# Three of ten groups scaled on VectorE, the tree in two parts, and copies of g first in the tail

### What is the reference?

```python
for idx, s in enumerate([128, 128, 128]):
    w = weights[idx].reshape(39, fk, s)
    out = jnp.einsum('bid,bjd,ijs->bsd', x0, xk, w) + biases[idx][None, :, None]
    outs.append(out)
    xk = out
z = jnp.sum(jnp.concatenate(outs[1:], axis=1), axis=-1)
h = jnp.concatenate([z, dense_ctx], axis=1)
h = jnp.maximum(h @ W_top1 + b_top1, 0.0)
h = jnp.maximum(h @ W_top2 + b_top2, 0.0)
y = h @ W_top3
```

### Which lines change?

VectorE scales groups 3, 6 and 9 (onto what ScalarE left of groups 0, 5 and 8) instead of 4 and 9 (onto 2 and 7); ScalarE keeps seven groups. `m` has 28 leaves instead of 32, and the bias `b1` is an operand of its own, added where group 9 has one field more than group 8. The first addition of the tree is 512 elements wide instead of 1024; the first two additions stand behind the scaling of group 3 and the other three behind that of group 6. The products for layer 0 and the diagonal stand at other places of VectorE's order. The two accumulating DMAs wait for other groups. In the tail ScalarE's four copies of g stand ahead of the waits for the MLP's loads.

```diff
--- before.py
+++ after.py
@@ -39,18 +39,18 @@
 
 GROUPS = 10
 FIELDS = [range(4 * n, 4 * n + 4) for n in range(8)] + [range(32, 35), range(35, 39)]
-DVE_GROUPS = (4, 9)
-ACT_GROUPS = (0, 1, 2, 3, 5, 6, 7, 8)
+DVE_GROUPS = (3, 6, 9)
+ACT_GROUPS = (0, 1, 2, 4, 5, 7, 8)
 BANKS = 5
-RING = BANKS - 1
 NA, ND = len(ACT_GROUPS), len(DVE_GROUPS)
 SLOTS = QBLOCKS * GROUPS
 
 
 
-LEAVES = 32
+
+LEAVES = 28
 STEPS = 5
-ONTO = {4: 2, 9: 7}
+ONTO = {3: 0, 6: 5, 9: 8}
 STORED = 16 * PARTS
 
 
@@ -61,8 +61,9 @@
 LAYER2_AT = {20 + n: range(2 * n, min(2 * n + 2, F)) for n in range(20)}
 
 
-def leaf(i):
-    return i if i < 16 else i - 4
+def leaf(n, k):
+
+    return 4 * ACT_GROUPS.index(n) + k
 
 
 def bass_dlrm_cin_tower(nc, t):
@@ -100,6 +101,7 @@
         vh = sb("vh", [P, 2, QPOINTS], F32R)
         vl = sb("vl", [P, 2, QPOINTS], F32R)
         m = sb("m", [P, 2, LEAVES, S])
+        b1 = sb("b1", [P, S])
         y = sb("y", [P, QBLOCKS, S])
         g = sb("g", [P, FX, SEGB])
         z1 = sb("z1", [P, BATCH])
@@ -299,17 +301,18 @@
             def add_low(q, c):
 
                 b = q * QBLOCKS + c
-                pool.wait_ge(act_scaled, b * NA + ACT_GROUPS.index(3) + 1 + RING)
-                pool.wait_ge(dve_scaled, b * ND + 1 + 1)
+                pool.wait_ge(act_scaled, (b + 1) * NA + ACT_GROUPS.index(4) + 1)
+                pool.wait_ge(dve_scaled, (b + 1) * ND + DVE_GROUPS.index(3) + 1)
                 pool.sem_inc(additions_begun, 1)
                 pool.dma_start(m[:, c % 2, 0:8, :], m[:, c % 2, 8:16, :], accum_op=ALU.add).then_inc(low_added[c], 16)
 
             def add_mid(q, c):
 
                 b = q * QBLOCKS + c
-                pool.wait_ge(act_scaled, b * NA + ACT_GROUPS.index(6) + 1 + RING)
+                pool.wait_ge(act_scaled, (b + 1) * NA + ACT_GROUPS.index(7) + 1)
+                pool.wait_ge(dve_scaled, (b + 1) * ND + DVE_GROUPS.index(6) + 1)
                 pool.sem_inc(additions_begun, 1)
-                pool.dma_start(m[:, c % 2, 16:20, :], m[:, c % 2, 20:24, :], accum_op=ALU.add).then_inc(mid_added[c], 16)
+                pool.dma_start(m[:, c % 2, 20:24, :], m[:, c % 2, 16:20, :], accum_op=ALU.add).then_inc(mid_added[c], 16)
 
             def quad(q, par, before, looks=True):
 
@@ -365,10 +368,11 @@
                 if c == 0 and n == 0:
                     pe.wait_ge(vh_ready, q + 1)
                     pe.wait_ge(vl_ready, q + 1)
-                if n in DVE_GROUPS:
-                    pe.wait_ge(dve_scaled, b * ND + DVE_GROUPS.index(n) + 1)
+                occupant, since = (n - BANKS, b + 1) if n >= BANKS else (n + GROUPS - BANKS, b)
+                if occupant in DVE_GROUPS:
+                    pe.wait_ge(dve_scaled, since * ND + DVE_GROUPS.index(occupant) + 1)
                 else:
-                    pe.wait_ge(act_scaled, b * NA + ACT_GROUPS.index(n) + 1)
+                    pe.wait_ge(act_scaled, since * NA + ACT_GROUPS.index(occupant) + 1)
                 pts = slice(c * P, (c + 1) * P)
                 cols = slice(FIELDS[n][0] * S, (FIELDS[n][-1] + 1) * S)
                 out = pt[:, n % BANKS, 0:len(FIELDS[n]) * S]
@@ -429,10 +433,10 @@
                     if at in LAYER2_AT and seg is not None and par == 0:
                         layer2(q, LAYER2_AT[at], q + 2)
 
-            pe.sem_inc(act_scaled, RING)
-            pe.sem_inc(dve_scaled, 1)
-
-            pe.wait_ge(consts_in, 16 * 6)
+            pe.sem_inc(act_scaled, NA)
+            pe.sem_inc(dve_scaled, ND)
+
+            pe.wait_ge(consts_in, 16 * 5)
             pe.wait_ge(w0_ready, 1)
             pe.wait_ge(xrow_in, 16)
             turn_x(0)
@@ -456,7 +460,8 @@
                 gram(q, c)
             layer2(QUADS, range(F))
 
-            pe.wait_ge(act_scaled, QUADS * QBLOCKS * NA + RING)
+            pe.wait_ge(act_scaled, (QUADS * QBLOCKS + 1) * NA)
+            pe.wait_ge(dve_scaled, (QUADS * QBLOCKS + 1) * ND)
             pe.wait_ge(mlp_in, 11 * 16)
             pe.wait_ge(mlp_split, 5)
             hidden1(0)
@@ -488,12 +493,11 @@
             act.dma_start(mask[:], t["mask"]).then_inc(consts_in, 16)
             act.dma_start(b0[:], t["b0"]).then_inc(consts_in, 16)
             act.dma_start(b2[:], t["b2"]).then_inc(consts_in, 16)
-            for half in range(2):
-                act.dma_start(m[:, half, LEAVES - 1, :], t["b1"].partition_broadcast(P)).then_inc(consts_in, 16)
+            act.dma_start(b1[:], t["b1"].partition_broadcast(P)).then_inc(consts_in, 16)
             act.dma_start(w1raw.rearrange("p (i s) -> p i s", s=S),
                           t["w1"].rearrange("(i j) s -> j i s", j=S)).then_inc(w1_in, 16)
 
-            act.wait_ge(consts_in, 16 * 6)
+            act.wait_ge(consts_in, 16 * 5)
             nc.scalar.activation(b2x[:], b2[:], ACT.Copy, scale=float(D)).then_inc(b2_ready, 1)
             act.wait_ge(w1_in, 16)
             nc.scalar.activation(w1h[:], w1raw, ACT.Copy).then_inc(w1h_ready, 1)
@@ -518,7 +522,7 @@
                     act.wait_ge(summed, (b + 1) * STEPS)
                 act.wait_ge(t_ready, b * GROUPS + n + 1)
                 for k, i in enumerate(FIELDS[n]):
-                    ins = nc.scalar.activation(m[:, c % 2, leaf(i), :], pt[:, n % BANKS, k * S:(k + 1) * S], ACT.Copy,
+                    ins = nc.scalar.activation(m[:, c % 2, leaf(n, k), :], pt[:, n % BANKS, k * S:(k + 1) * S], ACT.Copy,
                                                scale=x[:, par, c, i:i + 1])
                 ins.then_inc(act_scaled, 1)
 
@@ -583,13 +587,13 @@
                     cols = slice(half * 512, (half + 1) * 512)
                     nc.scalar.activation(zh[c][:, cols], z[:, cols], ACT.Copy).then_inc(mlp_rounded, 1)
 
+            for c in range(QBLOCKS):
+                keep_g(QUADS - 1, c, SEGQ - 1)
             act.wait_ge(mlp_in, 11 * 16)
             act.wait_ge(t_ready, QUADS * QBLOCKS * GROUPS)
             act.wait_ge(z_kept, SEGMENTS - 1)
             nc.scalar.activation(dense_r, dense.rearrange("p a n -> p (a n)"), ACT.Copy).then_inc(mlp_rounded, 1)
             nc.scalar.activation(wt1d_r, wt1d, ACT.Copy).then_inc(mlp_rounded, 1)
-            for c in range(QBLOCKS):
-                keep_g(QUADS - 1, c, SEGQ - 1)
             nc.scalar.activation(wt1h, wt1, ACT.Copy).then_inc(mlp_rounded, 1)
             round_z(0)
             act.wait_ge(summed, (QUADS * QBLOCKS + 2) * STEPS)
@@ -638,12 +642,13 @@
 
                 b = q * QBLOCKS + c
                 dve.wait_ge(x_ready, q + 1)
-                dve.wait_ge(act_scaled, b * NA + ACT_GROUPS.index(ONTO[n]) + 1 + RING)
+                dve.wait_ge(act_scaled, (b + 1) * NA + ACT_GROUPS.index(ONTO[n]) + 1)
                 dve.wait_ge(t_ready, b * GROUPS + n + 1)
-                for k, (i, onto) in enumerate(zip(FIELDS[n], FIELDS[ONTO[n]])):
-                    mm = m[:, c % 2, leaf(onto), :]
-                    ins = nc.vector.scalar_tensor_tensor(mm, pt[:, n % BANKS, k * S:(k + 1) * S], x[:, par, c, i:i + 1], mm,
-                                                         ALU.mult, ALU.add)
+                for k, i in enumerate(FIELDS[n]):
+                    mm = m[:, c % 2, leaf(ONTO[n], k), :]
+                    onto = mm if k < len(FIELDS[ONTO[n]]) else b1[:]
+                    ins = nc.vector.scalar_tensor_tensor(mm, pt[:, n % BANKS, k * S:(k + 1) * S], x[:, par, c, i:i + 1],
+                                                         onto, ALU.mult, ALU.add)
                 ins.then_inc(dve_scaled, 1)
 
             def add(q, c, step, first=False):
@@ -652,11 +657,11 @@
                 mm = m[:, c % 2, :, :]
                 if step == 0:
                     dve.wait_ge(low_added[c], (q + 1) * 16)
-                    dve.wait_ge(act_scaled, (b + 1) * NA + RING)
-                    dve.wait_ge(dve_scaled, (b + 1) * ND + 1)
+                    dve.wait_ge(act_scaled, (b + 2) * NA)
+                    dve.wait_ge(dve_scaled, (b + 2) * ND)
                 else:
                     dve.wait_ge(summed, (b + 2) * STEPS + step)
-                n, other = ((8, 24), (4, 4), (4, 16), (2, 2), (1, 1))[step]
+                n, other = ((4, 24), (4, 4), (4, 20), (2, 2), (1, 1))[step]
                 if step == 2:
                     dve.wait_ge(mid_added[c], (q + 1) * 16)
                 out = mm[:, 0:n, :]
@@ -681,26 +686,31 @@
 
                 for c in range(QBLOCKS):
                     before = (q, c - 1) if c else (q - 1, QBLOCKS - 1)
+                    if c == 0 and ahead > 0:
+                        product(q + 1, 1 - par, 2)
+                    scale(q, par, c, 3)
+                    if c == 3 and ahead > 0:
+                        split_v(q + 1, 1 - par)
+                    if c > 0 or n > 0:
+                        for step in range(2):
+                            add(*before, step)
+                    scale(q, par, c, 6)
+                    if c > 0 or n > 0:
+                        for step in range(2, STEPS):
```

(18 more changed lines are left out.)

### What does the profiler show before the change?

How to read it: one execution, slowest core, us unless ns; L and a number is a source line. 1 busy time by engine, 2 the same in 40 slices (tenths; PEclk the granted TensorE clock), 3 DMA queues, 4 the chain that set the end, 5 groups by cost and what they waited for, 6 DMA issues and landing times.

```text
span 1320.8 us, 23691 instructions
## 1 busy us (share of the span) xinstructions
PE 1265.5 (96%) x5080; PEld 936.9 (71%) x5080; DVE 913.6 (69%) x1964; ACT 1150.5 (87%) x4193; POOL 662.1 (50%) x643
## 2 busy tenths in 40 slices
PE   1799999999999999999999999999999999999878
PEld 0477777777787777777787777777777777777554
DVE  2388777778647778778746778778746777776720
ACT  1599999999969999999959999999968999999912
POOL 7765555565525556555535655556534556411200
PEclk9899999999999999999999999999999999999979
DMA  6686677676637676676645676676655677665500
GB/s 180 179 188 142 146 157 156 145 154 145 150 69 160 146 157 142 148 159 144 149 98 127 146 157 148 145 157 142 143 118 118 146 152 149 142 136 112 99 23 0
DMA packets 97211, 180.76 MB, mean 137 GB/s; under 512 B 17019, under 2 KB 30096, under 8 KB 97148
## 3 DMA queue, kind: packets, MB, share of 16 engines
q0 software_dynamic: 48128, 103.38, 45.4%
q1 hardware_dynamic: 46632, 73.10, 16.9%
q10 hardware_dynamic: 2388, 3.60, 0.9%
HBM read 74.20 MB, written 5.12 MB: 60 GB/s over the span
## 4 chain that ended last, share of the span: by engine, by line
PE 90%; ACT 3%; DVE 2%; DMA 1%; POOL 1%; issue 1%; SPq 0%; POOLq 0%; DVEq 0%; ACTq 0%
PE pt L375 21%; PE pt L377 21%; PE pt L376 21%; PE pv L359 14%; PE px L396 5%; PE pg L385 5%; ACT m L521 2%; DVE m L667 1%; PE px L351 1%; PE pt L472 1%; DMA m<-m 1%; POOL looked L286 1%; DVE m L645 0%; DMA pairs<-wt_dram 0%; PE pt L409 0%
## 5 line engine op out<-in xcount | busy, mean ns | idle before, releaser
L521 ACT ACTIVATE m<-pt,x 128x128 f32<-128x128 f32 x3968 | 1080.5, 432 | 82.5 <-PE pt L377 59.4
L375 PE MATMUL pt<-w1h,vh 128*128 128x512 f32 (+1 forms) x1280 | 629.8, 492 | 2.7 <-DVE vl L634 1.8
L377 PE MATMUL pt<-w1h,vl 128*128 128x512 f32 (+1 forms) x1280 | 499.5, 390 | 0.0
L376 PE MATMUL pt<-w1l,vh 128*128 128x512 f32 (+1 forms) x1280 | 499.0, 390 | 0.0
L645 DVE SCALAR_TENSOR_TENSOR m<-pt,x,m 128x128 f32<-128x128 f32 x1024 | 288.0, 344 | 287.5 <-PE pt L377 259.2
L286 POOL DMA_INDIRECT looked<-tables_dram,idx_now x330 | 383.0, 1161 | 124.8 <-issue 109.0
L667 DVE TENSOR_TENSOR m<-m 128x512 f32<-128x512 f32 (+2 forms) x512 | 389.7, 761 | 16.7 <-DMA m<-m 3.6
L305 POOL DMA_DIRECT2D m<-m x128 | 124.2, 970 | 407.2 <-DVE m L645 313.0
L375 PEld LDWEIGHTS pt<-w1h,vh 128*128 128x128 f32 x1280 | 241.1, 188 | 109.5 <-issue 52.4
L376 PEld LDWEIGHTS pt<-w1l,vh 128*128 128x128 f32 x1280 | 242.1, 189 | 97.3 <-issue 50.3
L377 PEld LDWEIGHTS pt<-w1h,vl 128*128 128x128 f32 x1280 | 241.0, 188 | 51.9
(11 more groups left out here) (51 smaller groups left out, 225.7 us busy)
## 6 DMA issues: line engine op xcount, KB each, us to landing
m<-m POOLq DMA_DIRECT2D x128, 512.0 KB, 5.2
pairs<-xt_dram SPq DMA_DIRECT2D x224, 234.0 KB
m<-m POOLq DMA_DIRECT2D x128, 256.0 KB, 4.9
fields<-xt_dram SPq DMA_DIRECT2D x32, 234.0 KB
looked<-tables_dram,idx_now POOLq DMA_INDIRECT x330, 4.1
xt_dram<-looked SPq DMA_DIRECT2D x64, 53.6 KB
xrow<-xt_dram SPq DMA_DIRECT2D x32, 78.0 KB
xt_dram<-looked SPq DMA_DIRECT2D x32, 48.8 KB
```

The lines of the kernel that those rows point to most:

```text
L375: pe.matmul(out, vh[:, par, pts], w1h[:, cols], start=True, stop=False)
L376: pe.matmul(out, vh[:, par, pts], w1l[:, cols], start=False, stop=False)
L377: pe.matmul(out, vl[:, par, pts], w1h[:, cols], start=False, stop=True).then_inc(t_ready, 1)
L521: ins = nc.scalar.activation(m[:, c % 2, leaf(i), :], pt[:, n % BANKS, k * S:(k + 1) * S], ACT.Copy, scale=x[:, par, c, i:i + 1])
```

### How long did it take before?

| what | before |
|---|---|
| median of 3 runs | 1324.02 us (1323.71 to 1325.09) |
| profiled execution, its own time | 1322.6 us |
| profiled execution, span of the trace | 1320.8 us |
| TensorE matmuls, busy | 1265.5 us (96%) |
| ScalarE, busy | 1150.5 us (87%) |
| VectorE, busy | 913.6 us (69%) |
| GpSimd, busy | 662.1 us (50%) |
| VectorE additions of the tree, 128x1024, mean of one (200 to 1200 us) | 1214 ns |
| the same, 128x512 | 703 ns |
| the same, 128x256 | 425 ns |

### Did it help?

The edit cost 1.8% of the run time.

The kernel after takes 1348.03 us (median of 4 runs, 1346.13 to 1348.20) against 1324.18 us for the kernel before: a ratio of 1.0176, 95% interval 1.0158 to 1.0194. It is 24 us slower; the forecast was 1311.5 us.

The account below looks back on a forecast made before the run. The prediction took TensorE to bound the steady part, with no change there, and put the gain in the tail and last quad: 1324 less 12.5 is 1311.5 us, range 1307 to 1318.

Parts of the forecast that it names:

- Three runs, the tree and the products still fit a block of some 9.4 us. I expect no change there.: Steady part: VectorE's three scaling runs, tree and products fit each block of some 9.4 us, so no time change.
- The way to slower that was named: Steady part: VectorE frees banks 3, 1, 4 too late, TensorE stalls 0.8 us in 31 quads; 1336 us; slower 0.06.
- In the steady part TensorE sets the pace.: Steady part: TensorE bounds it, waiting 0.2 us in all for ScalarE's pt copy; ScalarE hides behind it.
- The forecast's load on VectorE, some 77 us more: Steady part: one more run of four, 1.12 us, less about 0.5 us for the first addition, over 128 blocks.
- The last quad gets 3 us shorter.: Last quad: four fewer of ScalarE's 31 scalings per block save about 1 us a block, some 3 us in all.
- The copies of g ahead of the loads save the rest of 12.5 us.: Tail: pg products no longer wait for MLP loads; pz products start near 1255.5 instead of 1267.98, 12.5 us with last quad.
- the forecast 1253.5: Tail: last sum near 1253.5 us, after last scaling near 1248 and the second addition by DMA near 1252.
- A shorter pause of TensorE may give back 1 us of clock, or nothing.: Tail, pz products: clock averages 0.75 over their first 6 us; a shorter pause may return 1 us or nothing.

### Why was the prediction wrong?

The main cause of the slowdown: in the last block of a quad, the change moves the first of VectorE's products for layer 0 from ahead of the block's first scaling to behind the whole tree. TensorE needs that product in the next quad right behind the first two groups and waited for it 27 times, 1.03 us each; the last layer-0 product came 34.5 us later than before. With this product alone put back the changed kernel took 1314.78 us instead of 1348.03, and with it alone put late the kernel before took 1362.99 us instead of 1324.52.

- **"Three runs, the tree and the products still fit a block of some 9.4 us. I expect no change there."** This is the step that failed: it put the steady part at nothing, and that part grew by 34.5 us. The fit itself was right: with the product put back, the same work runs, TensorE waits for no layer-0 product after the start, and for banks of pt only 1.4 us in all between 60 and 1205 us. But a sum over a block tells nothing of when each piece is due. The product needed to be done about 5.4 us after the scaling of group 3 began; 5.6 us of other work stood ahead of it (1.05 + 0.67 + 1.48 + 1.04 + 1.38 us, start to start, in the last block of a quad), and it takes 0.68 us itself. The Trainium skill, "Perfetto Trace Analysis", section "Per-engine timelines", calls ScalarE, VectorE and GpSimd strict FIFO; the trace agrees: the product stood behind that 5.6 us of work, although, put ahead of it, it ran without a wait for its own data and TensorE's waits for banks of pt grew by only 0.5 us in all.
- **The way to slower that was named** (the diagonal product or the split of v makes VectorE free the pt banks too late, 0.8 us in each of 31 quads, 25 us in all, 1336 us). The kind was right, a VectorE that is late by about a microsecond in each quad; the object was wrong. Waits for VectorE to free a bank come to 2.6 us in the whole trace; the 34.5 us came from the late product. That this forecast of 1336 us came near the measured 1348 is luck. The split of v does stand in the late run of work, with 0.67 us.
- **"In the steady part TensorE sets the pace."** True of the kernel before and of the changed kernel with the product put back, where some 120 us less busy time on ScalarE gained nothing: the last layer-0 product started at 1211.24 us, against 1210.22 before. In the changed kernel as it stands VectorE set the pace at the start of 27 quads. The forecast's load on VectorE, some 77 us more, was too high: its busy time grew by 56 us.
- **The last quad gets 3 us shorter.** It did not: from the last layer-0 product to the end of the pt matmuls 39.2 us passed, against 39.4 before. ScalarE has less to do, but the trace shows a ring in its place: the scaling of group 6 waits for ScalarE's group 5 (2.01 us at 1258.65), the last three additions stand behind it, and ScalarE's group 0 of the next block waits for the last addition (0.88 us at 1252.96), as it reuses that half of `m`. The trees began at 1255.24 and 1263.52 us, 8.3 apart; before, at 1240.35 and 1248.34, 8.0 apart. That the ring is what holds it was read from the trace and not tried.
- **The copies of g ahead of the loads save the rest of 12.5 us.** The mechanism was right, and the size (9.5 us without the last quad) nearly so: the stretch from the end of the pt matmuls to the 78 products for pz fell from 18.4 to 7.5 us. With the tail's order alone in the kernel before, the time fell by 8.2 us to 1316.29. With the product put back, the last sum was done at 1256.56 us instead of the forecast 1253.5, the 3 us that the last quad did not give, and the time of 1314.78 lies inside the forecast range of 1307 to 1318.
- **A shorter pause of TensorE may give back 1 us of clock, or nothing.** In the changed kernel it gave nothing: the 78 products took 18.57 us, against 18.55 before. In the two faster kernels it cost time, which the forecast left out: 20.09 us with the product put back and 19.88 us with the tail's order alone. The last part shows the clock there.

### What carries over to other kernels?

Where one engine works in order for several consumers, do not stop at whether its work fits the period: write down for each piece when its consumer wants it and how much stands ahead of it. A piece whose data is ready early and whose consumer is the engine that sets the pace belongs ahead of work with slack: putting this one product back was worth 33 us. In a change of several parts, ask of every moved line, also of one moved only in passing, what its old place gave it: here it was 6.8 us of lead.

### What did the runs show of the hardware?

The granted clock of TensorE can take back a part of what an earlier start of the tail gains. Windows of the kernel with the product put back (stretch, length, busy time and count of PE, PEld, DVE, ACT, POOL, then PEclk, DMA share, GB/s):

```profile
1255.00:1260.00 5.00, 2.77 (x5) 1.68 (x6) 1.42 (x4) 0.44 (x1) 0.00 (x0) 0.50 0.54 157
1260.00:1265.00 5.00, 5.00 (x14) 3.92 (x13) 3.35 (x4) 3.87 (x6) 0.00 (x0) 0.52 0.00 1
1265.00:1270.00 5.00, 5.00 (x25) 4.41 (x24) 0.97 (x2) 0.00 (x0) 0.00 (x0) 1.00 0.00 0
```

After its last pt matmul TensorE had only pairs of pg products with pauses of 0.7, 0.6 and 2.5 us between them, and the clock stood at half (1.2 of 2.4 GHz) when the products for pz began at 1258.66; 14 of them ran in five microseconds, against 25 at full clock. But the changed kernel with the product left late has the same pairs with the same pauses, and there the clock stayed full until 1291 us (the same view):

```profile
1285.00:1290.00 5.00, 1.55 (x4) 0.60 (x4) 4.43 (x11) 1.09 (x3) 2.05 (x2) 1.00 0.76 156
1290.00:1295.00 5.00, 4.33 (x12) 3.21 (x13) 0.04 (x1) 1.56 (x3) 0.00 (x0) 0.66 0.40 120
```

There it fell as the products for pz began at 1291.48 (1.00 from 1290 to 1291 us, 0.55 in the next microsecond) and was full again from 1295 on. So the same work met the fall at another moment; why, no run here shows. In the kernel before the fall came in a pause of 11.6 us, and the last three pairs of pg products and the first products for pz ran at half clock (the same view):

```profile
1260.00:1265.00 5.00, 2.47 (x4) 1.00 (x4) 1.90 (x2) 2.20 (x4) 0.00 (x0) 0.50 0.00 0
1265.00:1270.00 5.00, 3.76 (x8) 2.19 (x8) 1.19 (x2) 3.04 (x6) 0.00 (x0) 0.50 0.00 0
1270.00:1275.00 5.00, 5.00 (x23) 4.33 (x22) 1.24 (x3) 0.12 (x1) 0.00 (x0) 0.90 0.00 0
```

So with the product put back, of the 9.3 us by which the pz products began earlier (1267.98 to 1258.66), 1.5 us went back in products at half clock (20.09 against 18.55 us). The Trainium skill, "TensorE: Matmul & The Clock Gate", Part 1, says that the array runs at half clock after it has been idle and returns to full when it has been kept busy. The windows of the kernel before agree: half after the pause of 11.6 us, full again among the pz products. With the product put back the clock fell although no pause was longer than 2.5 us.
